# Cross-attention with a routed FFN: where GpSimd's first weight splits and one FFN chunk stand

## What was changed

GpSimd's splits 0 to 2 wait for the low part of group 0 (`lo_ready`) instead of its normalized rows (`n2_ready`). The first split of the turns of groups 1 and 2 waits for their positions (`pos_ready`) instead of their normalized rows. On TensorE, chunk 52 of the shared FFN (`NK * (NG - 3)`) stands in front of the transposes of group 14 in the loop's last pass, instead of behind the loop. Nothing else moves, and the work is the same.

```diff
@@ GpSimd
             norm1(2)
             rstd2(0)
             number_rows(0)
-            pool.wait_ge(T.n2_ready, 1)
+            pool.wait_ge(T.lo_ready, 1)
             for n in range(3):
                 split(n)
             rstd1(3)
@@
                 if is_late(i - 2):
                     to_lists(i - 2)
                 if i < 4:
-                    pool.wait_ge(T.n2_ready, i)
+                    pool.wait_ge(T.pos_ready, i)
                 for n in halves(i)[0:1]:
                     split(n)
                 if i + 2 < NG:
@@ TensorE
                     up(n)
                 if down_now:
                     down(d, 0)
+                if i == NG - 1:
+                    up(NK * (NG - 3))
                 transpose_n2(a)
                 transpose_probs(i)
                 if down_now:
@@
                     keys(i + 1)
 
             end = NG - 1
-            up(NK * (NG - 3))
             attend(end)
             down(NG - 4, 0)
             up(NK * (NG - 3) + 1)
```

## The program it belongs to

```python
x = x + xattn(ctx, ctx, layernorm(x))          # one head, softmax over 77 keys, output projection and bias
h = layernorm(x).reshape(-1, 128)
def geglu(h, w1, w2, w3):
    return (gelu(h @ w1) * (h @ w2)) @ w3      # 128 -> 512 -> 128
shared = geglu(h, w1s, w2s, w3s)
idx = argmax(h @ Wg, axis=-1)                  # one of 8 experts
final = sum over e of where(idx == e, geglu(h, W1[e], W2[e], W3[e]), 0)
x = x + shared + final
```

## Baseline

| | |
|---|---|
| time before, median of 3 | 451.61 us (451.17 to 452.58) |
| the profiled execution | 451.88 us, span 450.0 us |
| TensorE / VectorE / ScalarE / GpSimd busy | 93% / 64% / 59% / 55% of the span |
| groups with attention, up to the first routed tile's transpose | 0 to 251.92 us |
| TensorE's wait before the transposes of group 14's normalized rows (L1128) | 2.27 us, until 226.06 us |
| group 2: end of its normalization, end of its positions (VectorE) | 52.81 us, 53.50 us |
| GpSimd's wait for the weight load ahead of split 2 | 0.76 us, until 27.16 us |

### One profiled run, no edit

The page is one execution under the profiler, slowest core; times in us unless marked ns, Lnnn a source line. Parts: engine busy times, 40 slices in busy tenths (PEclk is TensorE's granted clock), DMA queues, the critical chain, the costliest instruction groups (busy, mean ns, idle before and its releaser), DMA issues. The chain is left out here.

```text
span 450.0 us, 10181 instructions
## 1 busy us (share of the span) xinstructions
PE 419.8 (93%) x3116; PEld 382.3 (85%) x3116; DVE 289.3 (64%) x819; ACT 263.6 (59%) x475; POOL 246.5 (55%) x388
## 2 busy tenths in 40 slices
PE   5778998999999999999889899999999999999993
PEld 4566887888888889787777899999999999999983
DVE  2666766678666676576567666757667666666553
ACT  2437564756566565656543376767666766767720
POOL 6786587667867787767674024433434433434330
PEclk9969999999999999999989999999999999999998
DMA  8122231334123422364125332223223223221006
GB/s 252 52 71 85 85 82 55 82 108 106 42 71 109 109 66 69 82 194 134 66 95 141 92 114 76 89 58 96 63 87 94 61 82 86 69 83 42 13 19 189
DMA packets 36012, 40.14 MB, mean 89 GB/s; under 512 B 4086, under 2 KB 29432, under 8 KB 35968
## 3 DMA queue, kind: packets, MB, share of 16 engines
q1 hardware_dynamic: 28464, 25.51, 21.5%
q0 software_dynamic: 5344, 12.63, 8.0%
q10 hardware_dynamic: 2160, 1.47, 1.1%
HBM read 24.60 MB, written 15.44 MB: 89 GB/s over the span
## 5 line engine op out<-in xcount | busy, mean ns | idle before, releaser
L535 POOL DMA_INDIRECT y<-row_buf,res x61 | 59.2, 971 | 89.8 <-DVE row_buf L924 81.2
L654 ACT CAST w_t<-w 128x1024 fp32r x82 | 85.3, 1044 | 9.1 <-issue 7.1
L494 POOL DMA_INDIRECT token_rows<-stage,pos x64 | 64.2, 1003 | 25.2 <-issue 22.7
L1275 PE MATMUL bank<-xh,w_t 128*128 128x256 f32 x240 | 72.3, 301 | 0.0
L662 ACT ACTIVATE sge<-bank 128x512 f32<-128x512 f32 x71 | 42.4, 597 | 50.7 <-PE bank L1277 48.6
L1277 PE MATMUL bank<-xh,w_t 128*128 128x256 f32 x240 | 67.5, 281 | 0.0
L1276 PE MATMUL bank<-xl,w_t 128*128 128x256 f32 x240 | 67.4, 281 | 0.0
L583 ACT ACTIVATE sge<-bank 128x512 f32<-128x512 f32 x64 | 38.4, 600 | 47.8 <-PE bank L1147 43.6
L809 DVE TENSOR_TENSOR sg<-sge,bank 128x512 f32<-128x512 f32 x64 | 43.8, 685 | 34.7 <-PE bank L1147 19.5
L1145 PE MATMUL bank<-parts_s,w 128*128 128x512 f32 x128 | 58.6, 458 | 5.5 <-ACT sge L583 3.6
L905 DVE TENSOR_TENSOR sg<-sge,bank 128x512 f32<-128x512 f32 x60 | 41.1, 686 | 34.2 <-ACT sge L662 34.1
(11 more groups left out here) (185 smaller groups left out, 853.7 us busy)
## 6 DMA issues: line engine op xcount, KB each, us to landing
res<-token_rows SPq DMA_DIRECT2D x30, 257.0 KB, 2.8
res<-x SPq DMA_DIRECT2D x16, 256.0 KB, 4.3
raw<-L_ffn_W SPq DMA_DIRECT2D x16, 256.0 KB, 3.7
cxT<-ctx_t SPq DMA_DIRECT2D x16, 154.0 KB, 3.0
res<-token_rows SPq DMA_DIRECT2D x11, 128.5 KB, 2.1
token_rows<-padding SPq DMA_DIRECT2D x8, 128.5 KB, 4.7
token_rows<-stage,pos POOLq DMA_INDIRECT x64, 2.9
res<-y SPq DMA_DIRECT2D x4, 256.0 KB, 3.8
```

The lines of the kernel that those rows point to most:

```text
L494: nc.gpsimd.indirect_dma_start(rows, bass.IndirectOffsetOnAxis(ap=pos[g % 4][:, j:j + 1], axis=0), stage[g % STAGES][:, j * ROW:(j + 1) * ...
L535: nc.gpsimd.indirect_dma_start(out_rows, bass.IndirectOffsetOnAxis(ap=row_in[t.slot][:, j, 2 * D:ROW].bitcast(I32), axis=0), row_out[t.slo ...
L654: nc.scalar.copy(w12_t[t.slot % 2][:, w * 2 * F:(w + 1) * 2 * F], w12[:, bass.ds(e * (4 * F) + w * 2 * F, 2 * F)].bitcast(F32)).then_inc(T ...
L1275: mm(dst, hi, xh[q][:, :], start=True, stop=False)
```

## Forecast, written ahead of the run

The kernel was taken as a chain of groups across four engines, with GpSimd strictly in order. Root lateness (0 to 0.7 us) and group 2's wait (0.6) were summed as +0.5 to +1.4 us: 452.4 us, range 450.0 to 453.5.

## Measured

The edit cost 0.65% of the run time.

The changed kernel is slower: 454.44 us (median of 11), against 451.61 us before; ratio 1.0065, 95% interval 1.0048 to 1.0082. The profiled execution took 454.59 us, its span is 452.8 us, 2.8 us longer than before.

A forecast was written before the change was run, and what follows sets the result against it.

The forecast's parts named there:

- no change: Whole kernel: time stays the same, chance 0.55; faster was given 0.18 and slower 0.27.
- VectorE's small operations are freed, and that is given back: Group 0: one-hot and position cast shrink, low parts come about 1.9 us earlier; group 1's later root takes that back.
- its 0.76 us wait for a weight load: GpSimd ahead of group 1's root: if this wait shrinks, the root ends earlier than about 38.9 us.
- what the late root costs: Group 1: root ends at about 38.9 us instead of 36.24, normalization took it up at 38.22; 0 to 0.7 us lost.
- the wait for the positions: Group 2: split waits for positions, 0.6 us; GpSimd then runs without a gap to group 3's root, for which VectorE idles.
- The outcome on the other side: GpSimd catches up before group 1's root; the 1.9 us stay, less 0.6 us in group 2; time 450.2 us.
- nothing from the chunk: Last groups: chunk fills TensorE's 2.27 us wait, but the last normalization waits for GpSimd's root of 235.07 us; no gain.
- Carried to the end: Groups after group 3: the early sum of +0.5 to +1.4 us stays to the end.

The follow-up runs named there:

- with the wait filled: Changed kernel plus 14 extra, unused 512-column matmuls on TensorE directly ahead of the transposes of group 1's normalized rows; 454.37 us against 451.68 for the kernel before, ratio 1.0061.

## Review

### Why the prediction failed: the right mechanism, with too small a sum

The forecast was +0.5 to +1.4 us, likeliest 452.4 us and at most 453.5, with "no change" the likeliest outcome; it came out at 454.44 us against 451.61, 2.83 us or 0.65% slower (0.48 to 0.82%).

**Main cause.** GpSimd's first splits of the weights were held back by 2.5 us (25.07 us instead of 22.55), and the reciprocal root of group 1 stands behind them in GpSimd's in-order program. It ended 2.65 us later, at 38.89 us; VectorE idled 3.20 us for it and TensorE 3.83 us behind that. The proof is one move: with that root alone put directly behind the first three held-back splits, ahead of the rest, the changed kernel's ratio to the kernel before fell from 1.0065 to 0.9997 (0.9977 to 1.0018). The first wait alone, without the other two edits, gave 1.0072 (1.0044 to 1.0101).

**Right: VectorE's small operations are freed, and that is given back.** The prediction let the one-hot and the position cast of group 0 shrink, the low parts come 1.9 us earlier, and the late root take that back. One-hot and position cast fell from 1.09 and 1.08 us to 0.19 and 0.17, and the low parts came 2 us earlier. The Trainium skill ("SBUF — State Buffer", section "SBUF: two separate sides") says that a VectorE operation with two SBUF inputs and a GpSimd operation that reads SBUF exclude each other for a whole instruction. The traces agree: with the wait filled, a product of two SBUF tiles of 32 columns began during a split's subtraction (47.50 to 48.78 us) and ended at 48.82, after 0.97 us instead of 0.18; VectorE's products with a PSUM operand kept 0.68 us beside splits. The position cast has a single SBUF input and was stretched as well. What was won was more than forecast: in the kernel before TensorE's granted clock was 0.50 (1.2 GHz) from 28 to 32 us, in the changed kernel 1.00 (2.4 GHz), and the residual of group 1 began 4.17 us earlier (27.75 us instead of 31.92). The root took back that too. GpSimd did not catch up on the way: its 0.76 us wait for a weight load, which the prediction thought might shrink, was 0.76 us again.

**Failed step: what the late root costs, right in place and too small in size.** The prediction took 0 to 0.7 us, the lateness of group 1's normalization itself; that was 0.66 us. It ended the sum there. By the normalization of group 2 the loss was 1.30 us (31.63 against 30.33 us since group 0's). In the profiled execution the difference is TensorE's clock: the trace shows a granted clock of 0.50 from 37 to 40 us, in which no matmul ran, and 1.00 again after 44 us. The work of these microseconds is a chain of short TensorE and ScalarE steps, and it took 0.84 us longer (8.41 instead of 7.57 us from group 1's normalization to group 2's residual), of which 0.20 us came back in the next step. The Trainium skill ("TensorE: Matmul & The Clock Gate", section "What's actually happening") has the low clock as the default, which activity releases; the trace agrees on the fall. With the first wait alone the clock stayed low to 49 us, with TensorE busy for 4.83 of the last 5 us, and the residual was 3.60 us late. Yet taking the low clock away did not take the loss away: with the wait filled by idle matmuls the trace shows a clock of 1.00, and the ratio to the kernel before was still 1.0061 (1.0039 to 1.0083). In that trace the 32-column product then met a split, and group 2's normalization was as late as in the changed kernel (31.69 us).

**Right in direction, partly missed: the wait for the positions.** The prediction added 0.6 us because group 2's split waits for the positions instead of the normalized rows. (Its table gives 0.69 us, 52.81 to 53.50; and its two terms, 0 to 0.7 and 0.6, add up to 0.6 to 1.3 us. The outcome on the other side, 451.61 - 1.9 + 0.6, is 450.3 us and not 450.2.) In the changed kernel it was 0.57 us, and the normalization of group 3 was paced by GpSimd, as forecast (1.88 us of idle VectorE). The sum to there, from the rows: 0.66 + 0.84 - 0.20 + 0.57 = 1.87 us, against +0.5 to +1.4. Alone, though, this wait cost 1.07 us to that point and 0.35% (0.18 to 0.52%) in time: in group 1's turn it moved a split fully onto a small VectorE operation (0.95 us instead of 0.45). The prediction gave that turn no cost. The two waits don't add up (0.72 and 0.35% alone, 0.65% together, with wide intervals); one reason that the traces show is that in the changed kernel the same small operation met no split (0.18 us).

**Right: nothing from the chunk.** With the chunk on TensorE moved alone the kernel took 1.0010 (0.9993 to 1.0027) of the time before. It filled TensorE's wait, but VectorE's last normalization waits for GpSimd's root behind the list writes, and the padding writes and first tile follow from it.

**Carried to the end, and added to.** The prediction carried the loss through the later groups unchanged. In the profiled execution it grew by another 0.60 us by the first routed tile (2.47 us), in groups 8 to 10: before, VectorE idled 1.26 us in group 8 for GpSimd; in the changed kernel a split fell on group 9's normalization, which took 2.55 us instead of 1.12:

```profile
155.96 2.55 DVE L770 TENSOR_SCALAR stage<-res,st,rs 128x128 f32<-128x128 f32 x4 [0.43 <-POOL rs L474]
...
156.47 0.61 POOL L464 CAST w<-raw 128x512 fp32r<-128x512 f32 x1 [0.55 <-DMA raw<-L_ffn_W]
```

The split starts when its weight load lands, 3.2 us after the issue here and 4.1 us before. That this is an accident of landing times is read from the traces and was not tried.

**Open: how much of it is the clock.** The profiled execution of the changed kernel had a mean granted clock of 0.989, but 8 of its 11 executions had 0.979 or 0.980, so in most of them the low clock lasted longer than this trace shows; where, no trace shows. Those eight took 454.14 to 455.10 us, the other three 452.87, 453.23 and 454.59 us.

### What to carry to other kernels

When a task on an in-order engine is held back to spare a neighbour, list what stands behind it on that engine and give each item its new time; if something there feeds the critical chain, move it ahead in the same edit. And a sum of delays should not stop at the first late item: a new wait of some 4 us on TensorE can bring the low clock with it, and every shift decides anew which small VectorE operation meets a GpSimd operation. Filling a wait gains nothing where another engine releases the next step last: here the moved chunk cut TensorE's wait from 2.27 to 0.56 us, and moved alone it changed nothing in the time (1.0010).

### What the runs showed of the hardware that was not expected

The lower clock around a wait came and went very differently. In the changed kernel it fell as a wait of 3.83 us began (a mean of 0.65 from 36 to 37 us) and was at 1.00 again by 44 us; with the first wait alone it was still 1.00 two microseconds into a wait of 4.33 us, fell near its end, and stayed at 0.50 to 49 us, with the engine busy most of the time behind the wait in both. It differed between executions too: behind the same wait of 0.86 us for the low parts, the changed kernel's trace shows 1.00, and that of the kernel with the root ahead 0.50 from 25 to 27 us. And a meeting with a GpSimd split cost VectorE's 32-column operations up to 0.8 us (0.97 and 0.95 us instead of 0.18, about five times what they take alone), while operations with an input in PSUM (0.68 us) were not touched.
